# A perceiver kernel: the first steps of its two cross attentions in another order

## What was changed

Constants and weights: the projection weights and biases of keys and queries go out on ScalarE's queue instead of SyncE's. VectorE's conversion of the identity (`ident_bf`) and the mask `own_wide` move from ahead of the statistics to behind the splitting of the queries, just before the reductions of batch 0; a first `Sqrt` on ScalarE stands ahead of the statistics. The keys of batch 0 are interleaved with the two halves of layer norm and queries. GpSimd's second memset of the ones (`pool_ones(po, 0, 1)`) moves into batch 0. The second half of the queries is laid out after batch 3 instead of before batch 0. The lead is 3, 6, 9, 10 units in batches 1, 2, 3, 4. The row's first part (`dve_mpart`) follows the last unit of its batch, wherever that falls. The addition of the output bias to x (`dve_bias`) moves from before batch 0 to the end of batch 1. The stacking of the second attention's first keys is cut into four chunks, one behind the loads of each of four experts.

```diff
@@ -168,7 +168,7 @@
             return arena[:, at:at + n]
 
 
-        d_first, d_proj, d_rest = sem("d_first"), sem("d_proj"), sem("d_rest")
+        d_first, d_kq, d_proj, d_rest = sem("d_first"), sem("d_kq"), sem("d_proj"), sem("d_rest")
         s_ones = sem("s_ones")
         d_ctx = [[sem(f"d_ctx{n}_{j}") for j in range(NCH)] for n in range(2)]
         d_kst = [[sem(f"d_kst{n}_{j}") for j in range(NCH)] for n in range(2)]
@@ -252,9 +252,13 @@
         def pbuf(b, t):
             return (13 * b.number + t) % PBUFS
 
+        def begun(b):
+
+            return min(EARLY, 3 * b.number) if 0 <= b.number < B - 1 else 0
+
         def ahead_of_row(b):
 
-            return EARLY - 1 if 1 <= b.number < B - 1 else 0
+            return max(begun(b) - 1, 0)
 
         def slot(b, u):
 
@@ -266,8 +270,8 @@
 
         def units_at(b, k):
 
-            start = b.number == 0
-            units = (2 * k, 2 * k + 1) if start and k < EARLY else (EARLY + k,)
+            first, more = begun(b), max(begun(b + 1) - begun(b), 0)
+            units = (first + 2 * k, first + 2 * k + 1) if k < more else (first + more + k,)
             pairs = [(b + 1 + u // UNITS, u % UNITS) for u in units]
             return [(n, u) for n, u in pairs if n.exists()]
 
@@ -276,9 +280,9 @@
 
 
         FIRST = [(consts[:, :], a["consts"]), (x_tok[:, :, :], x_dram)]
-        PROJ = [(w_k[0][:, :], a["wk0"]), (b_k[0][:, :], a["bk0"].rearrange("(c o) -> c o", o=1)),
-                (w_v[0][:, :], a["wv0"]), (w_q[0][:, :], a["wq0"]), (b_q[0][:, 0:1], a["bq0"].rearrange("(c o) -> c o", o=1)),
-                (b_v[0][:, :], a["bv0"].rearrange("(c o) -> c o", o=1)),
+        KEY_QUERY = [(w_k[0][:, :], a["wk0"]), (b_k[0][:, :], a["bk0"].rearrange("(c o) -> c o", o=1)),
+                     (w_q[0][:, :], a["wq0"]), (b_q[0][:, 0:1], a["bq0"].rearrange("(c o) -> c o", o=1))]
+        PROJ = [(w_v[0][:, :], a["wv0"]), (b_v[0][:, :], a["bv0"].rearrange("(c o) -> c o", o=1)),
                 (b_o[0][:, :], a["bo0"].partition_broadcast(128)), (w_o[0][:, :], a["wo0"])]
         REST = [(w_q[1][:, :], a["wq1"]), (b_q[1][:, 0:1], a["bq1"].rearrange("(c o) -> c o", o=1)),
                 (w_k[1][:, :], a["wk1"]), (b_k[1][:, :], a["bk1"].rearrange("(c o) -> c o", o=1)),
@@ -317,18 +321,23 @@
                 sp.dma_start(k_stack[b.par][slot:QROWS:SLOTS, :, c0:c0 + n],
                              k_parts[:, part, c0:c0 + n]).then_inc(d_kst[b.par][j], 16)
 
+        def compact(sp, L, g):
+
+            sp.wait_ge(s_qs, 2 * L + g + 1)
+            half = slice(NTOK // 2 * g, NTOK // 2 * g + NTOK // 2)
+            for slot, part in enumerate(Q_SLOT):
+                sp.dma_start(q_compact[slot:QROWS:SLOTS, :, half], q_parts[:, part, half]).then_inc(d_qc[g], 16)
+
         def sp_xattn(sp, L):
             b0 = Bt(L, 0, 0)
             sp.wait_ge(s_xnT, 2 * LN_OF[f"x{L}"] + 1)
-            chunk = NCH if L else 0
-            for g, ahead in ((0, NCH if L else 1), (1, NCH)):
-                for j in range(chunk, ahead):
+            if L:
+                compact(sp, L, 0)
+            else:
+                for j in range(NCH):
                     sp_stack(sp, b0, j)
-                chunk = ahead
-                sp.wait_ge(s_qs, 2 * L + g + 1)
-                half = slice(NTOK // 2 * g, NTOK // 2 * g + NTOK // 2)
-                for slot, part in enumerate(Q_SLOT):
-                    sp.dma_start(q_compact[slot:QROWS:SLOTS, :, half], q_parts[:, part, half]).then_inc(d_qc[g], 16)
+                    if j == 0:
+                        compact(sp, L, 0)
             for j in range(NCH):
                 sp_ctx(sp, b0 + 2, j)
             for j in range(NCH):
@@ -341,6 +350,8 @@
                             sp_ctx(sp, b + 3, j)
                         if (b + 2).exists():
                             sp_stack(sp, b + 2, j, reader=b)
+                if b2.i == 1:
+                    compact(sp, L, 1)
 
             batches(L, pair)
             if L == 0:
@@ -508,7 +519,6 @@
 
         def pe_xattn(pe, L):
             b0, after = Bt(L, 0, 0), AFTER[L]
-            pe_keys_ahead(pe, b0, range(NCH if L else 1, NCH))
             pe.wait_ge(s_qf, 2 * L + 2)
             pe_keys_ahead(pe, b0 + 1, range(2))
             for j in range(NCH):
@@ -518,6 +528,7 @@
                 pe_max(pe, b0, u, banks=AHEAD_BANKS)
                 if u in (PAIRS // 2, PAIRS + PAIRS // 2):
                     pe_K_ahead(pe, b0 + 1, 2 + u // PAIRS)
+            pe.wait_ge(s_const, 6)
             pe_mrow(pe, b0)
             pe.wait_ge(s_kf, nth(4, b0 + 1, 3))
             pe.wait_ge(s_V, nth(4, b0, 3))
@@ -716,7 +727,6 @@
 
         def act_xattn(ac, L):
             b0, after = Bt(L, 0, 0), AFTER[L]
-            act_keys_ahead(ac, b0, range(NCH if L else 1, NCH))
             act_keys_ahead(ac, b0 + 1, range(1))
             for j in range(NCH):
                 act_V(ac, b0, j, PVB + j % 2)
@@ -795,37 +805,51 @@
                 nc.vector.scalar_tensor_tensor(out=xs, in0=ps[:, PREP, 0:D], scalar=keep[:, tile], in1=xs,
                                                op0=ALU.mult, op1=ALU.add).then_inc(s_x, 1)
 
+        def dve_qparts(v, L, g):
+            half = slice(NTOK // 2 * g, NTOK // 2 * g + NTOK // 2)
+            v.wait_ge(s_qf, 2 * L + g + 1)
+            v_link(v, nc.vector.tensor_copy(q_parts[:, 0, half], q_full[:, half]))
+            v_link(v, nc.vector.tensor_tensor(q_rest[:, half], q_full[:, half], q_parts[:, 0, half], ALU.subtract))
+            v_link(v, nc.vector.tensor_copy(q_parts[:, 1, half], q_rest[:, half]))
+            nc.vector.tensor_tensor(q_parts[:, 2, half], q_rest[:, half], q_parts[:, 1, half], ALU.subtract).then_inc(s_qs, 1)
+
+        def dve_constants(v):
+            nc.vector.tensor_copy(ident_bf[:, :], ident).then_inc(s_const, 1)
+            v_link(v, nc.vector.tensor_copy(own_wide[QROWS:SROWS, :, :], own_pair.unsqueeze(2).broadcast_to([MROWS, PAIRS, 2 * S])))
+            v.wait_ge(d_proj, 16 * len(PROJ))
+            dve_wkr(v, 0)
+
         def dve_wkr(v, L):
             v_link(v, nc.vector.tensor_copy(w_kr[L][:, 0, :], w_k[L][:, :]))
             nc.vector.tensor_tensor(w_kr[L][:, 1, :], w_k[L][:, :], w_kr[L][:, 0, :], ALU.subtract).then_inc(s_wr, 1)
 
         def dve_xattn(v, L):
             b0 = Bt(L, 0, 0)
-            for g in range(2):
-                half = slice(NTOK // 2 * g, NTOK // 2 * g + NTOK // 2)
-                v.wait_ge(s_qf, 2 * L + g + 1)
-                v_link(v, nc.vector.tensor_copy(q_parts[:, 0, half], q_full[:, half]))
-                v_link(v, nc.vector.tensor_tensor(q_rest[:, half], q_full[:, half], q_parts[:, 0, half], ALU.subtract))
-                v_link(v, nc.vector.tensor_copy(q_parts[:, 1, half], q_rest[:, half]))
-                nc.vector.tensor_tensor(q_parts[:, 2, half], q_rest[:, half], q_parts[:, 1, half], ALU.subtract).then_inc(s_qs, 1)
+            dve_qparts(v, L, 0)
+            if L == 0:
+                dve_normed(v, 0, 1)
+            dve_qparts(v, L, 1)
+            if L == 0:
+                dve_constants(v)
             for u in range(UNITS):
                 dve_red(v, b0, u, banks=AHEAD_BANKS)
             dve_mpart(v, b0)
             dve_mrow(v, b0)
-            dve_bias(v, LN_OF[f"x{L}"], b_o[L])
 
             def pair(b2, first, last):
                 for b in (b2, b2 + 1):
                     for k in range(UNITS):
-                        if k == UNITS - EARLY and (b + 1).exists():
-                            dve_mpart(v, b + 1)
                         if k == UNITS - 1:
                             if (b + 1).exists():
                                 dve_mrow(v, b + 1)
                             if not first:
                                 (dve_x if b.off else dve_norm)(v, b2 - 2)
+                            elif b.off:
+                                dve_bias(v, LN_OF[f"x{L}"], b_o[L])
                         for n, u in units_at(b, k):
                             dve_red(v, n, u)
+                            if u == UNITS - 1:
+                                dve_mpart(v, n)
 
             batches(L, pair)
             end = Bt(L, B // 2, 0)
@@ -893,9 +917,6 @@
             pool_qmax(po, b0 + 1)
             for j in range(2):
                 pool_low(po, b0 + 2, j)
-            if L:
-                po.wait_ge(s_cl, nth_split(b0 + 2, 1))
-                pool_ones(po, L, 1)
 
             def pair(b2, first, last):
                 for b in (b2, b2 + 1):
@@ -903,6 +924,9 @@
                         pool_qcur(po, b + 1)
                     if (b + 2).exists():
                         pool_qmax(po, b + 2)
+                    if first and b.off == 0:
+                        po.wait_ge(s_qmax, nth(1, b + 2))
+                        pool_ones(po, L, 1)
                     for j in range(NCH):
                         if (b + 2).exists():
                             pool_split(po, b + 2, j)
@@ -910,7 +934,7 @@
```

(68 more changed lines are left out.)

## The computation

```python
x = x + L0_xattn(keys=ctx, values=ctx, query=layernorm(x))      # [16,1601,128] keys
x = x + L0_attn(layernorm(x))                                   # causal linear attention
x = x + L0_ffn(layernorm(x))                                    # 8 experts, top 2, 128 -> 512 -> 128
x = x + L1_xattn(layernorm(x), ctx, ctx, mask)
x = x + L1_attn(layernorm(x))
x = x + L1_ffn(layernorm(x))

def xattn(values, keys, query, Wq, bq, Wk, bk, Wv, bv, Wo, bo):
    q, k, v = split(query @ Wq + bq), split(keys @ Wk + bk), split(values @ Wv + bv)
    energy = einsum('bhqd,bhkd->bhqk', q, k) / sqrt(8)
    out = einsum('bhqk,bhkd->bhqd', softmax(energy, axis=-1), v)
    return merge(out) @ Wo + bo
```

## Where the time went without the edit

| what | us |
|---|---|
| median of 3 runs | 1203.11 (1202.42 to 1203.57) |
| the profiled execution, its span | 1203.71, 1201.9 |
| TensorE matmul, VectorE, ScalarE, GpSimd busy | 1057.1, 849.4, 785.9, 644.6 |
| first maxima unit's matmul starts, first attention | 37.71 |
| VectorE's 32 reductions of batch 0 from there | 15.50 |
| TensorE busy of 24 us in the loop, 85 to 109 | 23.70 |
| VectorE busy in the same stretch | 19.79 |
| granted TensorE clock, 38 to 58 and 85 to 109 | 0.67 and 1.00 |
| stacking issues among the expert loads (L317 x24) | from 568.58, 19.59 long |
| first maxima unit's matmul starts, second attention | 665.44 |

### One profiled run, no edit

How to read it: one execution, slowest core, us unless ns; L and a number is a source line. 1 busy time by engine, 2 the same in 40 slices (tenths; PEclk the granted TensorE clock), 3 DMA queues, 4 the chain that set the end, 5 groups by cost and what they waited for, 6 DMA issues and landing times.

```text
span 1201.9 us, 34226 instructions
## 1 busy us (share of the span) xinstructions
PE 1057.1 (88%) x14146; PEld 804.9 (67%) x14146; DVE 849.4 (71%) x1765; ACT 785.9 (65%) x1166; POOL 644.6 (54%) x568
## 2 busy tenths in 40 slices
PE   4699999999999996879898899999999999994644
PEld 1267777777777773448796377777777777774523
DVE  6778888888888836473114788888888888827577
ACT  2368887888878775243343378878888788674645
POOL 5947777677776601123210967777777777401400
PEclk9689999999999998579899699999999999996776
DMA  4735455554554440011310545554455544300000
GB/s 138 181 97 138 124 140 140 132 131 124 144 137 131 104 110 1 2 45 34 102 45 20 143 109 133 143 138 130 123 133 140 140 128 126 84 3 0 1 1 18
DMA packets 143339, 117.63 MB, mean 98 GB/s; under 512 B 47560, under 2 KB 128592, under 8 KB 143184
## 3 DMA queue, kind: packets, MB, share of 16 engines
q1 hardware_dynamic: 143184, 115.44, 36.7%
HBM read 33.02 MB, written 0.52 MB: 28 GB/s over the span
## 4 chain that ended last, share of the span: by engine, by line
PE 65%; DVE 24%; ACT 4%; issue 4%; POOL 2%; DMA 1%; SPq 1%; ACTq 0%; POOLq 0%; DVEq 0%
PE ps L437 14%; PE ps L452 13%; PE ps L464 12%; DVE row_max L757 9%; PE ps L418 6%; PE ps L412 5%; PE ps L1248 4%; PE ps L1236 3%; DVE max_parts L767 2%; DVE q_cur L774 1%; PE ps L479 1%; ACT probs L675 1%; PE ps L401 1%; PE ps L372 1%; DVE max_parts L765 1%
## 5 line engine op out<-in xcount | busy, mean ns | idle before, releaser
L757 DVE TENSOR_REDUCE row_max<-ps 128x1 f32<-128x401 f32 (+1 forms) x1024 | 554.6, 571 | 141.4 <-PE ps L437 125.1
L675 ACT ACTIVATE probs<-ps 128x1024 f32<-128x1024 f32 (+1 forms) x416 | 418.0, 1025 | 108.7 <-PE ps L452 99.3
L437 PE MATMUL ps<-arena,q_max 96*128 96x401 bf16 (+1 forms) x1024 | 328.4, 347 | 16.8 <-DVE row_max L757 8.0
L452 PE MATMUL ps<-q_cur,arena 112*128 112x128 bf16 (+1 forms) x3328 | 255.7, 220 | 7.9 <-ACT probs L675 5.1
L452 PEld LDWEIGHTS ps<-q_cur,arena 112*128 112x128 bf16 (+1 forms) x3328 | 218.7, 99 | 41.8 <-ACT probs L675 7.3
L464 PE MATMUL ps<-probs,v_sb 128*18 128x128 f32 x6656 | 212.6, 274 | 0.0
L464 PEld LDWEIGHTS ps<-probs,v_sb 128*18 128x18 f32 x6656 | 168.3, 98 | 37.3 <-issue 28.9
L849 POOL TENSOR_TENSOR k_rest<-k_rest,k_parts 128x512 f32<-128x512 f32 (+1 forms) x128 | 133.2, 1041 | 102.5 <-ACT k_rest L659 102.5
L689 POOL TENSOR_TENSOR ctx_r<-ctxT,ctx_r 128x512 fp32r<-128x512 f32 x84 | 107.6, 1281 | 123.6 <-ACT ctx_r L683 123.6
L437 PEld LDWEIGHTS ps<-arena,q_max 96*128 96x128 bf16 x1024 | 95.9, 100 | 115.9 <-DVE row_max L757 53.0
L418 PE MATMUL ps<-w_v,ctxT 128*128 128x128 f32 (+1 forms) x832 | 130.6, 279 | 0.0
(11 more groups left out here) (237 smaller groups left out, 1130.9 us busy)
## 6 DMA issues: line engine op xcount, KB each, us to landing
arena<-k_parts SPq DMA_DIRECT2D x576, 128.0 KB, 2.7
ctxT<-in_ctx SPq DMA_DIRECT2D x96, 256.0 KB, 2.9
arena<-in_w SPq DMA_DIRECT2D x16, 256.0 KB, 2.9
arena<-k_parts SPq DMA_DIRECT2D x192, 16.2 KB, 1.9
q_compact<-q_parts SPq DMA_DIRECT2D x24, 128.0 KB, 2.4
ctxT<-in_ctx SPq DMA_DIRECT2D x32, 32.5 KB, 2.9
x_tok<-in_x SPq DMA_DIRECT2D x1, 512.0 KB, 4.2
out<-x_tok SPq DMA_DIRECT2D x8, 64.0 KB, 1.6
```

Source lines behind the costliest of these rows:

```text
L437: nc.tensor.matmul(ps[:, max_bank(b, u, banks), 0:n], q_max[b.par][:, p, :, :], k_stack[b.par][0:QROWS, p, c0:c0 + n], start=True, stop=Tr ...
L452: last = nc.tensor.matmul(SC[buf_of(b, t)][0:KT[t], p // 4, 128 * (p % 4):128 * (p % 4) + 128], k_stack[b.par][:, p, 128 * t:128 * t + KT[ ...
L675: nc.scalar.activation(probs[0:KT[t], pbuf(b, t), :].rearrange("k (a c) -> k a c", a=2), SC[buf_of(b, t)][0:KT[t], :, :], ACT.Exp).then_in ...
L757: nc.vector.tensor_reduce(row_max[:, j, p:p + 1], ps[:, max_bank(b, u, banks), 0:MAX_PART[j][1]], axis=AX.X, op=ALU.max).then_inc(s_red, 1)
```

## A guess before measuring

Inside the loop TensorE was taken to bound the kernel, with gains where it waits: 1203.1 - 9 (start) - 8 (experts) - 6 (batch 0, both attentions) = 1180 us, taken as 1181, range 1174 to 1189.

## Timing with the edit

About level: a run takes 0.3% more time than it did.

The changed kernel takes 1206.45 us (median of 13 runs, 1200.75 to 1210.36) against 1202.61 us (13 runs, 1198.44 to 1203.57) for the kernel before: 1.003 times as long, interval 1.0016 to 1.0045. The profiled execution took 1207.58 us, its span is 1205.8 us, 3.9 us longer than the span before.

What follows compares the result with a forecast made beforehand.

Steps and rivals of the forecast that it cites:

- 9 us at the start: Start, before the first maxima: mask behind the queries, key weights on a second queue, keys between layer norm halves; 9 us earlier.
- 8 us at the experts: Between fourth and fifth experts: stacking in chunks of about 4 us fits the slack, ending 5.9 us idle; 8 us off.
- 3 us in each attention: Batch 0, both attentions: bias addition of 1.24 us leaves the path, seven units leave batch 0; net 3 us each.
- may make TensorE wait once for the row, up to 0.5 us: Attention loop, period 24.5 us: a lead of only 3 may cost one TensorE wait, up to 0.5 us.
- the 2 us counted: Seven units leave batch 0 (VectorE 0.55 us each), return in batches 1 to 3 (TensorE 0.28 us each): about 2 us.
- the 1 to 2 us counted: Start: 1 to 2 us of the mask's 5.91 us returns before the reductions, already taken off the 9 us.
- The other side: Whole kernel, slower case: mask, lead and expert-load costs with the gains halved make 1207 us; chance of slower 0.02.
- the short lead stall three batches of each attention: Attention loops, slower case: the short lead stalls three batches of each attention by 2 us.
- Its other terms: Slower case: mask again takes 5.91 us right before the reductions; chunks delay on-time expert loads, four times 3 us.

## Afterwards

### Why the prediction was wrong

The prediction was 1181 us, 22 us less than before, as a sum of 9 us at the start, 8 us at the experts and 3 us in each attention. Measured were 1206.45 us against 1202.61. Of the 25 us between forecast and result, 10 are the layout of the queries' second half, which stood in no term, 9 are batches 1 to 3 under the short lead and the moved bias addition, and 7 are the start. With the first of them put back alone the kernel is faster than before: it alone turned a gain of 7 us into a loss of 4.

**Main cause.** The layout of the queries' second half, six DMA issues on SyncE's queue, was moved from before batch 0 to behind batch 3's stacking, and the prediction did not price it. In the steady loop that queue is well filled: six stacking issues take about 4 us, four chunks a batch of 25 us, and TensorE needs the first chunk of the batch after next about 1 us after it lands. The layout takes the queue 5 us and pushes that chunk back by 3.6 us; TensorE waits 2.2 us in the first attention and 3.7 us in the second, then runs part of the batch at the lower clock, and batch 4 takes 28.2 and 31.2 us instead of 24.7. With the layout put back alone, batch 4 took 24.7 and 24.8 us and the whole kernel 1195.45 us, 0.6% less than before: the move costs 11.0 us. Much of that is the clock and varies: over five kernels that all have the layout there, batch 4 took 25.5 to 31.4 us.

**The lead, and the claim that a short one "may make TensorE wait once for the row, up to 0.5 us".** Net 3 us a gain in each attention was forecast, from 7 units less in batch 0 and 7 more in later ones, with the bias addition out of the path. Batch 0 did gain 4.4 and 5.45 us. But batches 1 to 3 lost 6.7 and 6.65 us instead of the 2 us counted. Batch 2 is the surprise. It takes 24.5 us with the full lead and the bias addition before batch 0, 25.7 with the full lead and the addition at the end of batch 1, 26.7 with the short lead and the addition before batch 0, and 29.2 with both changed. Alone the addition costs 1.2 and the short lead 2.2 us, together 4.7 us. The addition's 1.22 us stand on VectorE ahead of reductions for which TensorE waits. The 2.2 us of the short lead are three units more (0.9 us of TensorE) and waits of 0.45 and 0.81 us for VectorE's reductions. With both, the first wait becomes 1.71 us and TensorE runs some 3 us behind it at the lower clock: the granted clock of the batch is 0.94 where the other two had 1.00. With the lead alone put back the kernel took 1201.04 us, so the slow build-up costs about 5 us and gains nothing net; with the addition alone put back it took 1206.12 us, so that move is worth nothing there. With the layout and the addition both put back the kernel took 1201.13 us, 5.7 more than with the layout alone; 4.7 us of the difference of the two profiles stand in the last but one batch of each attention, which only the clock made longer.

**The start, 9 us.** The mechanism was right, and the mask cost 0.69 us in its new place, less than the 1 to 2 us counted. The term was mis-sized: it measured 2.1 us, and the start took 53.1 to 55.4 us in five other kernels in which it differs at most by where the layout stands. Three things of the trace were not reckoned with. The key and query weights on ScalarE's queue landed at 8.9, the last 6.6 us after its issue (its issue before took 2.9 us to land), and TensorE's first matmul waited for them. VectorE's splitting of the queries then ran beside GpSimd's splitting of the keys and took 1.11 + 1.46 + 1.26 + 1.41 = 5.2 us for what took 0.42 + 0.69 + 0.43 + 0.69 = 2.2 us before. And the second half of layer norm stood behind it on VectorE, so that its transposes began at 23.83 and the values' matmuls ended at 35.0. With the normalising ahead of the splitting the row came 5.6 us earlier, at 49.55, 7.7 us before its time in the kernel before (about 1 us of it by weights that landed earlier). Most of the forecast 9 us was to be had, by another order.

The Trainium skill, page "SBUF — State Buffer", section "SBUF: two separate sides", says that VectorE and GpSimd arbitrate for one shared pair of ports as an exclusive lock, for a VectorE operation in certain modes or with two SBUF inputs (the latter only against a GpSimd operation that reads SBUF), and that whichever starts second is blocked for the whole instruction. The trace agrees: the stretched operations lie beside GpSimd's of 1.04 to 1.44 us each, and in the kernel before, where the same four took 2.2 us, GpSimd ran nothing at the time. On the other half of the queries they took 0.43 + 0.69 + 0.43 + 0.69 us, and there a small operation of GpSimd's beside them was the longer one, 0.86 us for what took 0.31 before.

**The experts, 8 us.** Right in mechanism and size: TensorE's idle 5.9 us and the slow group after it are gone, the experts take 8.0 us less, and with the stacking alone put back the kernel took 1214.51 us, 8.1 us more, and the experts 8.3. That the whole stretch between the attentions is 7.9 us shorter is luck in part. Up to the middle of the first expert 3.5 us came with a higher granted clock (0.84 instead of 0.77) in unchanged code, and behind the experts 3.6 us went again: 2.8 of them because the second attention's memset on GpSimd was moved, so that two products of GpSimd now run beside the two small operations of VectorE ahead of the row, which take 1.71 + 1.81 instead of 0.58 + 0.17 us. No term of the prediction held that cost. (It is read from the traces; no run put the memset back.) That the 3.5 us are the clock and not the change shows in six kernels with the same code there, which took 106.6 to 110.3 us for it, against 110.06 before.

**The other side.** The way named for a slower kernel had the short lead stall three batches of each attention, which batch 2 bears out in part. Its other terms did not come: the mask was cheap, the expert loads were in time. Its own terms (6 + 12 + 12 us, and half of 23 us of gains) make some 1221 us, not the 1207 it named, so that its nearness to the measured 1206 is chance. The layout on the queue, which did decide, stood in the diff and was in neither sum.

**The lower clock.** In the second attention the wait of 3.7 us is 58% of batch 4's excess of 6.4 us; the clock took most of the rest. The Trainium skill, page "TensorE: Matmul & The Clock Gate", section "What's actually happening", has the half rate as the default state, released by activity. The trace agrees in so far as every fall looked at here stands behind a wait of TensorE, but the length of one wait does not tell whether it falls: here it fell behind waits of 2.2 and 3.7 us in batch 4 and of 1.71 us in batch 2, and stayed up behind waits of 1.83 us (with the full lead put back) and 2.00 us (with the bias addition put back), whose batches show a granted clock of 1.00. Waits of 0.61, 0.15 and 0.28 us left it up in one kernel, and in another it fell behind the same three.

### What to carry to other kernels

When an issue moves into a steady loop, price it in the queue it joins: how full that queue is in a period, and how long before its use the next transfer lands. Here 1 us of slack met 5 us of issues, and a queue that holds 1% of the chain of waits before set the loss. Work taken out of a poorly filled first step comes back in steps that are bound by one engine, and two small costs that fall together can be more than their sum when the clock falls behind them (1.2 and 2.2 us alone, 4.7 us together); so read a change step by step with one marker in both traces, since gains at the start say nothing of the steps behind. And split a stage whose sum comes out as forecast: one of 7.9 us here was 8.0 of gain, 3.5 of luck with the clock and 3.6 of a new cost.

### What the runs showed of the hardware

- Six DMA issues of 128 KB on SyncE's queue took 3.8 to 5.3 us: stacking 3.77, 3.79 and 5.30 us in one batch, the layout in the same batch 5.07.
- A VectorE copy of 128x512 took 0.42 us alone and 1.11 us beside GpSimd's work; the mask's widening took 5.91 us beside GpSimd's memset and 0.69 us in its new place; an operation on 128x8 took 0.17 us alone and 1.81 us beside a GpSimd product of 1.89 us.
- Behind a wait of 2.20 us the next 5.3 us ran at a mean granted clock of 0.68, in the view of stretches of the kernel after (the wait, the slow stretch, the one behind it):

```profile
182.20:184.30 2.10, 0.00 (x0) 0.00 (x0) 1.57 (x2) 1.18 (x2) 2.02 (x3) 1.00 0.91 237
184.30:189.60 5.30, 5.26 (x69) 4.18 (x70) 2.21 (x4) 1.51 (x2) 1.69 (x2) 0.68 0.66 160
189.60:196.40 6.80, 6.55 (x92) 4.86 (x91) 6.26 (x13) 5.34 (x10) 3.92 (x5) 1.00 0.52 144
```

- The same code varies in how long it stays at the lower clock: the stretch between the attentions, with identical code, took 236.0 to 239.9 us in six kernels, and one late batch took 23.9 us at a granted clock of 1.00 and 27.1 us at 0.87, with TensorE idle for equally long. Differences of a few us between single profiles of such stretches carry no meaning.
